# A three-layer interaction tower on one core: gathers, loads and evictions taken in another order, one more split unit

**Trace summary.** One profiled execution on the slowest core, in us unless ns is written; L12 is line 12 of the kernel. 1 busy time (PEld: TensorE's weight loads), 2 busy tenths in 40 slices (PEclk: granted clock), 3 DMA queues, 4 the chain that ended last, 5 costly groups with the idle time before them and its releaser, 6 DMA issues.

```text
span 1345.5 us, 16444 instructions
## 1 busy us (share of the span) xinstructions
PE 1241.1 (92%) x3980; PEld 726.3 (54%) x3980; DVE 1043.7 (78%) x937; ACT 719.6 (53%) x903; POOL 996.8 (74%) x605
## 2 busy tenths in 40 slices
PE   0135999999999999999999999999999999999999
PEld 0113555655555555655555555565555565555545
DVE  2025878888988888888898888888899888889831
ACT  1104655566665565556566555556656665556442
POOL 7770468889888888888888888888898865556621
PEclk9857999999999999999999999999999999999999
DMA  8247454545666455555666655455566665544100
GB/s 178 43 105 187 107 113 115 120 115 135 140 140 140 120 118 117 117 117 120 136 140 140 140 119 122 114 119 116 119 137 140 140 138 125 124 110 128 44 0 1
DMA packets 103455, 157.98 MB, mean 117 GB/s; under 512 B 20954, under 2 KB 33131, under 8 KB 103245
## 3 DMA queue, kind: packets, MB, share of 16 engines
q1 hardware_dynamic: 93179, 154.16, 49.2%
q0 software_dynamic: 10176, 2.70, 2.1%
HBM read 152.91 MB, written 6.19 MB: 118 GB/s over the span
## 4 chain that ended last, share of the span: by engine, by line
PE 51%; issue 20%; POOL 19%; another core or an unknown queue 3%; DVE 3%; SPq 3%; ACT 1%; POOLq 0%; DVEq 0%; ACTq 0%; DMA 0%
PE curM L815 25%; POOL zl L291 12%; PE curM L832 7%; POOL emb L280 7%; PE curM L824 6%; PE curM L825 6%; PE curY L815 4%; DVE z L528 2%; PE h L910 1%; SPq L404 1%; ACT h L687 1%; ACT zh L660 0%; PE curY L825 0%; PE curY L824 0%
## 5 line engine op out<-in xcount | busy, mean ns | idle before, releaser
L291 POOL TENSOR_TENSOR zl<-z,zh 128x1024 fp32r<-128x1024 f32 (+1 forms) x281 | 673.1, 2401 | 263.3 <-ACT zh L660 256.2
L528 DVE TENSOR_TENSOR z<-xr,h 128x1024 f32<-128x1024 f32 x576 | 668.5, 1211 | 18.8 <-PE curM L815 13.9
L815 PE MATMUL curM<-z,wf 128*128 128x512 f32 (+2 forms) x1290 | 583.8, 601 | 3.2 <-issue 3.2
L660 ACT ACTIVATE zh<-z 128x1024 fp32r<-128x1024 f32 (+1 forms) x352 | 367.9, 1054 | 283.6 <-DVE z L528 247.0
L824 PE MATMUL curM<-zh,wl 128*128 128x512 f32 (+1 forms) x642 | 345.3, 538 | 27.6 <-ACT zh L660 26.4
L280 POOL DMA_INDIRECT emb<-in_tbl_dram,idx x312 | 319.5, 1024 | 67.8 <-issue 57.9
L815 PEld LDWEIGHTS curM<-z,wf 128*128 128x128 f32 (+2 forms) x1290 | 227.0, 189 | 215.3 <-issue 193.8
L581 DVE TENSOR_TENSOR zl<-z,zh 128x1024 fp32r<-128x1024 f32 (+1 forms) x71 | 136.1, 1918 | 180.9 <-ACT zh L660 180.9
L825 PE MATMUL curM<-zh,wh 128*128 128x512 f32 (+1 forms) x642 | 252.0, 393 | 0.0
L832 PE MATMUL curM<-zl,wh 128*128 128x512 f32 (+1 forms) x642 | 204.5, 400 | 5.4 <-POOL zl L291 3.5
L824 PEld LDWEIGHTS curM<-zh,wl 128*128 128x128 f32 (+1 forms) x642 | 121.7, 190 | 102.0 <-issue 49.8
(11 more groups left out here) (97 smaller groups left out, 356.8 us busy)
## 6 DMA issues: line engine op xcount, KB each, us to landing
xr<-xT SPq DMA_DIRECT2D x384, 192.0 KB
xs<-xT SPq DMA_DIRECT2D x288, 156.0 KB
xq<-xT SPq DMA_DIRECT2D x64, 256.0 KB
emb<-in_tbl_dram,idx POOLq DMA_INDIRECT x312
xs<-xT SPq DMA_DIRECT2D x64, 78.0 KB
xT<-xc SPq DMA_DIRECT2D x32, 78.0 KB
xr<-in_L_rec_W_dram SPq DMA_DIRECT2D x16, 144.0 KB
xT<-xc SPq DMA_DIRECT2D x32, 40.0 KB
```

Of the source, the lines that this page charges most:

```text
L291: nc.gpsimd.tensor_tensor(zl[0:n, SNUM[r, u] % NL, :], z[0:n, z_slot(r, u), :], zh[0:n, SNUM[r, u] % NH, :], ALU.subtract).then_inc(lo_poo ...
L528: return nc.vector.tensor_tensor(z[:, slot, :].rearrange("p (a n) -> p a n", a=2), x, h, ALU.mult)
L660: nc.scalar.activation(zh[0:n, SNUM[r, u] % NH, :], z[0:n, z_slot(r, u), :], ACT.Copy).then_inc(hi_ready, 1)
L815: mm = nc.tensor.matmul(cur[:, :], wf[rows, full_at(u), a, :], z[rows, z_slot(r, u), a * N:(a + 1) * N], start=start and i == 0, stop=stop ...
```

**Timings so far.**

| engine | busy us | share of the span |
|---|---|---|
| TensorE, matmuls (PE) | 1241.1 | 92% |
| TensorE, weight loads (PEld) | 726.3 | 54% |
| VectorE (DVE) | 1043.7 | 78% |
| ScalarE (ACT) | 719.6 | 53% |
| GpSimd (POOL) | 996.8 | 74% |

**Reference program.**

```python
# B, F, D = 1024 rows, 39 fields, 16 dimensions; ids: (B, 39)
e = stack([tbl_f[ids[:, f]] for f in range(39)], axis=1)      # (B, 39, 16), tables of 1000 to 125000 rows
h, outs = e, []
for i, (W, b) in enumerate([(W0, b0), (W1, b1), (W2, b2)]):   # 128 outputs each
    z = einsum('bfd,bgd->bfgd', e, h)                         # every field times every hidden row
    cur = relu(einsum('bfgd,fgl->bld', z, W.reshape(39, -1, 128)) + b[None, :, None])
    h, direct = (cur[:, :64], cur[:, 64:]) if i < 2 else (None, cur)
    outs.append(direct)
z = concatenate(outs, axis=1).sum(-1)                         # (B, 256)
h = maximum(concatenate([z, dense_ctx], axis=1) @ W_top1 + b_top1, 0)
y = maximum(h @ W_top2 + b_top2, 0) @ W_top3                  # (B, 1), all float32
```

**Patch.**

- The second batch: 4 gathers, then a wait until SyncE has issued the xs loads of step 2 (x_begun), then 22 more; the last 13 are spread over round 0.
- Unit 19 goes from F to G: ten G units in a round instead of nine. In round 0 the G units below 16 go to VectorE, as they do in the rounds before.
- VectorE subtracts a D unit one unit later in rounds -3 and -2, and four units later in the others, instead of two.
- TensorE issues 28 matmuls of the identity after the first transposes.
- Layer 1 always accumulates in curM[0] and layer 2 in curM[1]; take2 moves from unit 0 to unit 5, copy_emb from 0 to 6, copy_xc from 2 to 11 (14 in rounds that start a batch), the transposes from 1 to 3 (8).
- SyncE's waits and issues are put in the order of the units.

```diff
--- before.py
+++ after.py
@@ -33,14 +33,14 @@
 
 
 
-KINDS = "GFGFDGFGFF" + "FGFGDFGFGF" + "FGFF"
+KINDS = "GFGFDGFGFF" + "FGFGDFGFGG" + "FGFF"
 UNITS = len(KINDS)
 A_END, C_END = 10, 20
 FIRST, LAST = -3, STEPS - 1
 LOOP = 8
 LOOPED = (1, 25)
 NZ, NH, NL = 8, 4, 4
-LAG_SUB = 2
+LAST_AT = 5
 
 
 def present(r, u):
@@ -52,8 +52,27 @@
 
 
 def kind(r, u):
+
     k = KINDS[u]
-    return "D" if k == "G" and r < 0 else k
+    return "D" if k == "G" and (r < 0 or (r == 0 and u < 16)) else k
+
+
+def fresh(r):
+
+    return (r + 3) % PER_B == 0
+
+
+def turn_at(r):
+    return 8 if fresh(r) else 3
+
+
+def copy_at(r):
+    return 14 if fresh(r) else 11
+
+
+def lag(r):
+
+    return 1 if r < -1 else 4
 
 
 ORDER = [(r, u) for r in range(FIRST, LAST + 1) for u in range(UNITS) if present(r, u)]
@@ -102,6 +121,8 @@
 SPLIT_RUNS = [runs([u for u in PAIRED if (u < A_END) == (w == 0) and KINDS[u] != "F"]) for w in range(2)]
 FULL_RUNS = [runs([u for u in PAIRED if (u < A_END) == (w == 0) and KINDS[u] == "F"]) for w in range(2)]
 FIRST_FIELDS = 32
+EARLY_FIELDS, BETWEEN = 4, 26
+WARM = 28
 
 
 def cin_tower(nc, dense, ids, tables, w_top1, b_top1, w_top2, b_top2, w_top3, w0, w1, w2, b0, b1, b2, out):
@@ -225,6 +246,7 @@
         turned = sem("turned")
         xc_copied = sem("xc_copied")
         xT_written = [sem(f"xT_written{i}") for i in range(2)]
+        x_begun = sem("x_begun")
         xs_loaded = [sem(f"xs_loaded{i}") for i in range(4)]
         xr_loaded = [[sem(f"xr_loaded{i}_{k}") for k in range(3)] for i in range(2)]
         xq_loaded = [sem(f"xq_loaded{i}") for i in range(2)]
@@ -254,7 +276,7 @@
         block = ctx.enter_context(nc.Block())
 
         def l0_bank(s):
-            return curM[0] if s == 1 else curY
+            return curM[1] if s == 1 else curY
 
         def xk_bank(s):
             return {1: h2[:, 0:N], 2: h2[:, N:2 * N]}.get(s, xk[:, :])
@@ -296,11 +318,13 @@
                 b = (r + 7) // 4
                 part = (r + 7) % 4
                 gathers = list(range(F * part // 4, F * (part + 1) // 4)) if 1 <= r <= 24 else []
+                if r == 0:
+                    b, gathers = 1, list(range(BETWEEN, F))
                 if gathers and r == 1:
                     pool.wait_ge(gathered_first, 16 * FIRST_FIELDS)
                     pool.wait_ge(gathered[0], 16 * (F - FIRST_FIELDS) + 16 * F * j)
                     load_ids(2 + 2 * j, 0)
-                if gathers and part == 0:
+                if gathers and r > 0 and part == 0:
                     pool.wait_ge(turned, 4 * (b - 1) + 8 * j)
                     pool.nop(nofuse=True)
                 spread = [u for u in range(UNITS) if present(r, u)]
@@ -308,7 +332,7 @@
                 for n, u in enumerate(spread):
                     if kind(r, u) == "G":
                         subtract(r, u, j)
-                    if gathers and n == 2 and part == 0:
+                    if gathers and r > 0 and n == 2 and part == 0:
                         pool.wait_ge(idx_loaded[b % 2], 16 * (b // 2) + 16 * j)
                         pool.nop(nofuse=True)
                     while f < len(gathers) and (n - 2) * len(gathers) >= f * (len(spread) - 2) and n >= 2:
@@ -329,7 +353,9 @@
             for f in range(F):
                 gather(f, 0, gathered_first if f < FIRST_FIELDS else gathered[0])
             pool.wait_ge(first_idx_loaded[1], 16)
-            for f in range(F):
+            for f in range(BETWEEN):
+                if f == EARLY_FIELDS:
+                    pool.wait_ge(x_begun, 1)
                 gather(f, 1, gathered[1])
             round_(0)
             with pool.Fori(0, 3) as j:
@@ -368,25 +394,26 @@
 
             def round_(r, j=0):
                 t = r + 3
-                if t < STEPS:
-                    sp.wait_ge(xc_copied, t + 1 + LOOP * j)
-                    sp.nop(nofuse=True)
-                    write_x(t + LOOP * j, t % 2)
-                    sp.wait_ge(xT_written[t % 2], 32 * (t // 2 + 1) + 16 * LOOP * j)
-                    sp.nop(nofuse=True)
-                    for p in range(4):
-                        sp.wait_ge(z_ready, NUM[r - 1, C_END + p] + 1 + ZU * j)
+                for u in range(A_END, UNITS):
+                    if u == copy_at(r) and t < STEPS:
+                        sp.wait_ge(xc_copied, t + 1 + LOOP * j)
                         sp.nop(nofuse=True)
-                        load_xs(t + LOOP * j, p)
-                t = r + 2
-                if t < STEPS:
-                    sp.wait_ge(z_ready, NUM[r, A_END] + 1 + ZU * j)
-                    sp.nop(nofuse=True)
-                    load_xq(t + LOOP * j, t % 2)
-                    for k in range(3):
-                        sp.wait_ge(z_ready, NUM[r, A_END + 3 * k + 3] + 1 + ZU * j)
+                        write_x(t + LOOP * j, t % 2)
+                    if u == A_END and t - 1 < STEPS:
+                        sp.wait_ge(z_ready, NUM[r, A_END] + 1 + ZU * j)
                         sp.nop(nofuse=True)
-                        load_xr(t + LOOP * j, t % 2, k)
+                        load_xq(t - 1 + LOOP * j, (t - 1) % 2)
+                    if u in (A_END + 3, A_END + 6, A_END + 9) and t - 1 < STEPS:
+                        sp.wait_ge(z_ready, NUM[r, u] + 1 + ZU * j)
+                        sp.nop(nofuse=True)
+                        load_xr(t - 1 + LOOP * j, (t - 1) % 2, (u - A_END) // 3 - 1)
+                    if u == copy_at(r) + 3 and t < STEPS:
+                        sp.wait_ge(xT_written[t % 2], 32 * (t // 2 + 1) + 16 * LOOP * j)
+                        sp.nop(nofuse=True)
+                        for p in range(4):
+                            sp.wait_ge(z_ready, NUM[r - 1, C_END + p] + 1 + ZU * j)
+                            sp.nop(nofuse=True)
+                            load_xs(t + LOOP * j, p)
 
 
             sp.dma_start(idx[0][:, :], ids[0:P, :]).then_inc(first_idx_loaded[0], 16)
@@ -449,6 +476,7 @@
             for p in range(4):
                 sp.wait_ge(z_ready, NUM[-2, C_END + p] + 1)
                 load_xs(2, p)
+            sp.sem_inc(x_begun, 1)
             for k in range(3):
                 load_xr(1, 1, k)
             load_xq(1, 1)
@@ -616,9 +644,9 @@
                         sum_direct(r, j)
                     if u == 13 and r >= 1:
                         sum_last(r - 1, j)
-                    if NUM[r, u] >= LAG_SUB:
-                        lo = ORDER[NUM[r, u] - LAG_SUB]
-                        if kind(*lo) == "D":
+                    for back in (1, 4):
+                        lo = ORDER[NUM[r, u] - back] if NUM[r, u] >= back else None
+                        if lo is not None and lag(lo[0]) == back and kind(*lo) == "D":
                             subtract(*lo, j)
 
             for r in range(FIRST, 1):
@@ -713,13 +741,13 @@
                     act.wait_ge(z_ready, NUM[r, C_END - 1 if r >= 0 else UNITS - 1] + 1 + ZU * j)
                     if s >= 2:
                         act.wait_ge(sumA, s - 1 + LOOP * j)
-                take(i, h2, curM[r % 2], bias1, read1, direct[s % 2][H:P, :])
+                take(i, h2, curM[0], bias1, read1, direct[s % 2][H:P, :])
 
             def take2(s, j):
                 act.wait_ge(z_used, NUM[s, C_END - 1] + 1 + ZU * j)
                 if s >= 2:
                     act.wait_ge(sumB, s - 1 + LOOP * j)
-                relu(last[s % 2][:, :], curM[(s + 1) % 2][:, :], bias2[:, :], read2)
+                relu(last[s % 2][:, :], curM[1][:, :], bias2[:, :], read2)
 
             def round_(r, j=0):
                 if r == -2:
@@ -728,11 +756,11 @@
                 for u in range(UNITS):
                     if present(r, u):
                         hi(r, u, j)
-                    if u == 0 and r >= 1:
+                    if u == 6 and r >= 1 and fresh(r) and r <= STEPS - 4:
+                        copy_emb((r + 3) // PER_B, j)
+                    if u == LAST_AT and r >= 1:
                         take2(r - 1, j)
-                    if u == 0 and r >= 1 and (r + 3) % PER_B == 0 and r <= STEPS - 4:
-                        copy_emb((r + 3) // PER_B, j)
-                    if u == 2 and 0 <= r <= STEPS - 4:
+                    if u == copy_at(r) and 0 <= r <= STEPS - 4:
                         copy_xc(r + 3, j)
                     if u == A_END - 1 and r == -1:
                         for i in range(7):
@@ -838,19 +866,21 @@
                     if not present(r, u):
                         continue
                     if u < A_END:
-                        if u == 0 and r >= 1:
-                            pe.wait_ge(read2, r + LOOP * j)
-                        contract(r, u, j, curM[r % 2], u == 0, u == A_END - 1)
-                        if u == 1 and 0 <= r <= STEPS - 4:
+                        if u == 0 and r >= 0:
+                            pe.wait_ge(read1, 7 * (r + 1) + RU * j)
+                        contract(r, u, j, curM[0], u == 0, u == A_END - 1)
```

(12 more changed lines are left out.)

**Estimate beforehand.** Bound by ScalarE's stall behind the gathers in the opening, by a gapless TensorE from about 130 us; 1347.5 - 24 (opening) - 5 (rounds) = 1318.5 us, predicted as 1318 us, 8 in 10 between 1303 and 1336.

**After the run.** New time over old: 0.9791, so faster.

The changed kernel takes 1320.12 us (median; 1314.39 to 1322.27), against 1347.64 us before in the same comparison: a ratio of 0.9791, 95% interval 0.9777 to 0.9805. The profiled execution took 1324.99 us, its span is 1323.0 us, so it is some 5 us longer than the median; differences of a few us are read from it with that in mind.

What follows compares the result with a forecast made beforehand.

Steps and rivals of the forecast that it cites:

- The opening, forecast at -24 us: Before about 130 us: without the gathers' stall ScalarE evicts h 27 us earlier, less 3 us given back: -24 us.
- The deduction of 3 us: Opening: loads become the limit, about 10.8 MB must come before round 0 runs freely, so 3 us given back.
- The strongest way to slower: 22 gathers after the release stall ScalarE in round -1, GpSimd stretches gathering rounds 0.4 us: about 1357 us; slower 0.06.
- The rounds, forecast at -5 us: 32 rounds: split unit saves 0.36 us each, at most 11.5 us; half counted as GpSimd becomes nearly co-critical: -5 us.
- The warm-up, forecast at 0: Opening: the warm-up matmuls on TensorE only fill idle time, so 0 us.
- its first term: The opening's -24 us, from ending the gathers' hold on ScalarE's first h eviction and the slow load issue.

**Why the prediction was nearly right in the sum, and wrong in the rounds.**

**The main cause.** The kernel is 27.5 us faster because the 78 gathers of the first two batches no longer run back to back through the opening. In the kernel before, with the reordered gathers as the only change (and GpSimd's subtractions of round 0 moved to VectorE, to leave it free for them), the time was 0.9783 of before, against 0.9791 for the whole change. With the gathers put back up front in the changed kernel and everything else kept, the whole gain was lost: 1367.6 us with the warm-up matmuls (1350.2 for the kernel before beside it), 1358.6 us without (1349.0). The strongest rival, that the warm-up, the earlier subtractions of rounds -3 and -2 or the new order of loads won the opening, is excluded by both.

**The opening, forecast at -24 us: right in mechanism, 4.7 us too small.** The prediction said that the gathers held up ScalarE's first h eviction and SyncE's loads, and that both holds would go. The eviction moved from 108.72 to 75.69 us, where about 81 was forecast, eleven loads were issued in 4.51 us instead of 14.71, and units 8 to 10 of round 0 start 28.7 us earlier. The deduction of 3 us for loads as the next limit was not needed. One reading in it was wrong: it took TensorE to have finished ScalarE's input at 81.5 us, and ScalarE alone to stand from there to 108.72 us. 81.5 us is a modelled end, and TensorE's signal came with the eviction, as the next paragraph shows.

**What the gathers hold up.** It is not data: between 60 and 115 us the queues of the changed kernel move 196 GB/s (a DMA share of 0.92) and ScalarE has no wait longer than 5.8 us, while before they move 124 GB/s (0.45) and ScalarE stands 38 us. It is TensorE's work, or the signal of it. With the gathers up front and the warm-up kept, TensorE started matmuls that depend on nothing one at a time, with 1.7 to 3.2 us of idle time between, until 112.8 us, some 11 us after the last gather was issued. Before the change ScalarE's row says "remote": a semaphore was raised at the end of its wait, by work whose end the profile does not put there. This eviction waits for z_used alone, which only TensorE raises, and the trace has that update at 108.70 us, 27 us after the modelled end of the matmul that makes it (81.50); in the changed kernel the two are 75.67 and 75.65 us. With the gathers up front and no warm-up ScalarE stood 37.6 us until 110.1 us; the row names no releaser, but TensorE's next update of z_used there comes at 112.23 us, for a matmul that ends at 90.73 us by the model. Whether the matmuls themselves were late there, or only their signals, the trace does not tell.

Why the gathers hold TensorE up stays open. That its instructions come by the same DMA engines as the gathers, and are late there, would be one reason. The Trainium skill, "DMA: Bandwidth & Descriptors", section "Queues, rings and completion order", says that each DMA engine goes round the queues that have work, a whole packet at a time, and that queue row 14 is the runtime's own, used for refill among other things. The trace agrees in that the profile's page has a queue 14 of kind instruction, with 63 packets before; what the order of queues costs, no run here shows. But in the opening these queues had little to bring: from 60 to 115 us there is one packet of kind instruction before, one with the gathers put back up front, and three in the changed kernel, which is not held up. No run shows late instructions there.

**The strongest way to slower: did not happen.** The 22 gathers that follow the release, from 88 us on, did not stall ScalarE again. SyncE's issue does slow with them: twelve xr loads take 10.38 us from 87.89 us on, where twelve took 6.83 us from 73.70 us on. TensorE has no idle time above 2.2 us from 88 us until round 0. Why these gathers don't hold it up, when those of before did, stays open.

**The rounds, forecast at -5 us: wrong in sign.** This is the step that failed. The prediction sized the new split unit by its matmuls, 0.36 us a round, charged GpSimd's tenth subtraction as half of it, and put the reordered waits, the later VectorE subtraction and the fixed PSUM banks at zero. In the profiled execution, 5 us longer than the median, 28 rounds got 8.5 us longer; had all those 5 us fallen in the rounds, they would still be 3.5 us longer and not 5 shorter. Three things are in that:

- The unit's matmuls were sized right: from round 11 to round 12 the distance is 36.52 us with the unit split and 36.86 us with it in float32, though only 36.84 against 36.89 us a round earlier. Rounds that start a batch got longer with it: from round 20 to 22 it is 75.63 us with the unit split and 73.87 us without. Over 28 rounds the kernel with unit 19 back in float32 is 6.9 us shorter in its profiled execution, and it runs at 0.9764 of before, no slower than the whole change. So the unit brought nothing, where 5 us were counted.
- The reordering was not free of effect. With nine G units these rounds take about 36.9 us in the reordered kernel and about 37.4 us before. What changed in them: ScalarE no longer waits for the transposes ahead of its copy (2.4 us in all between 400 and 960 us, 83.1 us before) and VectorE no longer waits for zh. Moving that copy back to one unit behind the transposes, with ten G units, made the kernel take 1397 us.
- At the two jumps back of the loop VectorE now stands 7.25 and 7.05 us, where it stood at most 0.7 us before. With the loop written out on all engines the gaps go, 28 rounds take 1042.2 us instead of 1054.2, and the kernel runs at 0.9722 of before, 9 us faster than the change. Half a microsecond in each of 28 rounds is 14 us, and two gaps of 7 us take it back.

Why VectorE stands 7 us at the jump now and stood 0.7 us before is shown in part. VectorE's branch was followed by its next instruction after 4.0 us before (469.4 to 473.4 us) and after 8.0 us in the changed kernel (444.4 to 452.4 us). Before, VectorE had products in hand for 3.6 us of that; now it has them for 1.1 us. Neither the split unit, nor the gathers' order, nor the warm-up makes the long gap: with unit 19 in float32 it is 7.53 and 6.97 us, with the gathers put back up front and no warm-up 7.25 and 6.99 us, and in the kernel before with the gathers' order alone 0.80 and 0.56 us. It comes with the rest: the reordered waits and evictions, the later VectorE subtraction, the fixed PSUM banks. Which of these lengthens the jump was not isolated. Code that is fetched at the jump and comes late behind loads would fit: from 445 to 455 us the instruction queues move eight packets in the changed kernel and two with the loop written out. But before, there were seven such packets from 470 to 480 us, and the DMA share over the jump was the same, 0.72 against 0.73 now, while the jump took half the time. Loading xs earlier was meant to test it, but slowed ScalarE at the same time, and a gap of 6.17 us stayed.

**The warm-up, forecast at 0.** In the changed kernel it was not taken away alone. With the gathers up front it cost about 9 us, since TensorE took its matmuls one by one. The kernel with the gathers' order alone has none and reaches round 0 only 1.1 us after the changed one, but it lacks the rest of the change too, which with the gathers up front put round 0 back by 4.3 us (162.31 against 158.00 us). So the warm-up may bring some 1 to 5 us, and how much is not shown. It does act: the first four float32 matmuls of layer 0 take 1.88 us behind it and 3.75 us in the kernel without.

**The sum.** In the profiled execution the opening was 4.7 us and the end 2.3 us better than forecast, the rounds 13.5 us worse; the median execution is 5 us shorter than that one, and so lies within 2.2 us of the forecast. The errors had opposite signs and nearly cancelled: that the sum came out is luck, and only its first term is borne out.

**What to carry to other kernels.**

Where an idle stretch ends soon after a burst of GpSimd gathers, with no work at its end in the profile that could release it, move the burst: issue the gathers that the start needs, and spread the others over rounds in which the engines have work. Where the engine that waits follows TensorE, compare the modelled end of the matmul with the time at which its semaphore was raised before you call TensorE done. When a change shifts many waits at once, follow one place of the program round by round: the total was as forecast, and only the distances between rounds showed a gain of half a microsecond in most of them and a loss of 7 us at two jumps. An engine's copy placed one unit behind the engine that feeds it takes away the lead it had; put some units between them.

**What the runs showed of the hardware that was not expected.**

- With gathers in flight, independent 128 x 128 matmuls of one engine came singly, with 1.7 to 3.2 us of idle time between, for 50 us, and the clock granted to TensorE was 0.50 from 75 to 112 us, the lower of its two levels (1.2 GHz). At its start and behind the burst they came one after another.
- With 78 gathers back to back, the semaphore that a matmul raises was raised 27 us after the end that the profile models for the matmul (108.70 against 81.50 us); with the gathers interrupted, 0.02 us after it (75.67 against 75.65 us).
- A jump back of the loop of eight rounds took VectorE's sequencer 4.0 us in one kernel and 8.0 us in another, and left VectorE idle for 0.7 us and 7.2 us; with the loop written out VectorE had no gap there, and the three times longer straight code brought no new gap of that kind (2.1 us of waits without a releaser on these products, the longest 1.4 us).
